# Two transformer blocks with experts: the last stage's first two batches gated and added by VectorE, one power for two norms, new orders

## What was changed

In the expert stage `turn_back` comes one step later and directly behind the next `turn_rows`, and the first `turn_rows` comes ahead of `columns23(0)`. In the last stage batches 0 and 1 are gated and added by VectorE from the gathered rows, each tile in two operations; from batch 2 on ScalarE weighs and GpSimd adds, in two places of its list. The powers of norm 3 of batch t and of norm 4 of batch t - 2 become one operation of 128x4. The fillers ahead of the stage go from 40 to 36 and those after the first projection from 13 to 10. The lists of all four engines get new orders, in which VectorE's `products_q` has lag 1 and TensorE's `fold_heads` stands next to the projections.

```diff
+        gated = 2
             def gather_experts1(t):
+                if t == gated:
+                    rsqrt_both(0)
                 gather_experts(t, 1)
-            def add_experts(t):
+            def add_first(t):
                 rows = X[:, bass.ts(t, TPB), :]
-                pool.wait_ge(C["weighed"], TPB * K * (t + 1))
+                if t < gated:
+                    return
+                if t == gated:
+                    pool.wait_ge(C["x2"], gated)
+                pool.wait_ge(C["weighed"], TPB * K * (t + 1 - gated))
                 pool.tensor_tensor(rows, rows, e[t % 4][:, :, 0, :], ALU.add).then_inc(C["x2_0"], 1)
-                pool.wait_ge(C["x2_0"], t + 1)
+
+            def add_second(t):
+                rows = X[:, bass.ts(t, TPB), :]
+                if t < gated:
+                    return
+                pool.wait_ge(C["x2_0"], TPB * gated + t + 1 - gated)
                 pool.tensor_tensor(rows, rows, e[t % 4][:, :, 1, :], ALU.add).then_inc(C["x2"], 1)
+            def rsqrt_both(t):
+                i = t % 2
+                norms = slice(0 if t < B else 1, 2 if t >= 2 else 1)
+                if t < B:
+                    pool.wait_ge(N3["veps"], t + 1)
+                    if t >= 2:
+                        pool.wait_ge(C["qke"], t - 1)
+                        pool.wait_ge(C["rks_std"], t - 1)
+                if t >= 2:
+                    pool.wait_ge(N4["veps"], t - 1)
+                if t >= 4:
+                    pool.wait_ge(C["y4"], t - 3)
+                pool.tensor_tensor(rstd_both[i][:, norms], veps_both[i][:, norms], neg_halves[:, norms], ALU.pow)\
+                    .then_inc(norms_done, 1)
...
             run_steps(B, [
-                (rsqrt4, 5), (finish, 9), (gather_experts1, 1), (gather_experts0, 0), (rsqrt3, 2), (add_experts, 1)])
+                (add_second, 2), (gather_experts0, 1), (gather_experts1, 0), (rsqrt3, 2), (rsqrt4, 4),
+                (finish, 8), (add_first, 1)])
...
             run_steps(B, [
-                (weigh_experts0, 0), (evac_y4, 4), (center3, 1), (squares3, 1), (variance3, 1), (evac_p, 2),
-                (weigh_experts1, 0), (keep_x3, 3), (center4, 3), (exps_qk0, 1), (squares4, 3), (variance4, 3),
-                (gate_mix, 4), (exps_qk1, 1), (evac_x2, 0), (apply4, 3), (evac_x3, 2)])
+                (exps_qk0, 2), (apply4, 4), (exps_qk1, 2), (weigh_experts1, 0), (gate_mix, 5), (evac_x3, 3),
+                (evac_y4, 4), (evac_x2, 1), (evac_p, 2), (keep_x3, 3), (center4, 3), (center3, 1), (squares4, 3),
+                (squares3, 1), (variance4, 3), (variance3, 1), (weigh_experts0, 0)])
...
             run_steps(NG, [
-                (keep_rows, 3), (next_weights1_lo, 1), (rest_hidden01, 1), (rest_x_after, 0), (keep_columns_after, 2),
+                (keep_rows, 4), (next_weights1_lo, 1), (rest_hidden01, 1), (rest_x_after, 0), (keep_columns_after, 2),
                 (rest_hidden2, 1), (next_weights_hi, 1), (rest_hidden3, 1), (next_weights2_lo, 1)])
...
+            def gate_tile(t, n):
+                tile = t * TPB + n
+                dve.wait_ge(e_in[t % 4 * TPB + n], 32)
+                dve.scalar_tensor_tensor(X[:, tile, :], e[t][:, n, 0, :], GW[:, 0, tile:tile + 1], X[:, tile, :],
+                                         ALU.mult, ALU.add).then_inc(C["x2_0"], 1)
+                dve.wait_ge(C["x2_0"], TPB * t + TPB - n)
+                ins = dve.scalar_tensor_tensor(X[:, tile, :], e[t][:, n, 1, :], GW[:, 1, tile:tile + 1], X[:, tile, :],
+                                               ALU.mult, ALU.add)
+                if n == 0:
+                    ins.then_inc(C["x2"], 1)
...
+            gate_tile(0, 1)
+            gate_tile(0, 0)
...
             run_steps(B, [
-                (products_q0, 2), (products_q1, 2), (products_kv, 1), (sums, 1), (maxima, 0), (gate_values, 5)])
+                (gate_values, 5), (products_q0, 1), (maxima, 0), (gate_second1, 0), (products_q1, 1), (products_kv0, 0),
+                (gate_second0, 0), (products_kv1, 0), (sums, 0), (norm_q0, 0), (norm_k, 0), (norm_q, 0)])
...
             columns01(0)
+            turn_rows(1)
             columns23(0)
             run_steps(NG, [
-                (hidden, 1), (turn_rows, 0), (columns23_after, 2), (columns01_after, 1), (turn_back, 2)])
+                (hidden, 1), (turn_rows_after, 0), (turn_back, 3), (columns23_after, 2), (columns01_after, 1)])
...
-            keep_clock(40)
+            keep_clock(36)
...
                 if t == 0:
-                    keep_clock(13)
+                    keep_clock(10)
...
             run_steps(B, [
-                (mix_rk, 4), (sum_channels0, 2), (turn_x2, 0), (sum_channels1, 2), (sum_heads0, 1), (turn_y4, 3),
-                (project_v, 0), (project_qk, 0), (sum_heads1, 1), (mix_values, 5), (turn_x3, 2), (fold_heads, 1)])
+                (mix_rk, 4), (sum_channels0, 2), (mix_values, 5), (sum_channels1, 2), (turn_y4, 3),
+                (sum_heads0, 1), (turn_x2, 0), (sum_heads1, 1), (turn_x3, 2), (project_v, 0), (fold_heads, 1),
+                (project_qk, 0)])
```

More of the change, by code:

```diff
@@ L198, in build @@
         spare_c = sb("spare_c", [P, 1])
+        veps_both = two("veps_both", [P, 2, TPB])
+        rstd_both = two("rstd_both", [P, 2, TPB])
         square_sum4 = two("square_sum4", [P, TPB])
@@ L218, in build @@
         N2 = {n: sem("a2_" + n) for n in norm_names.split()}
-        norm_names = "squares0 squares veps nmean rstd nmr"
+        norm_names = "squares0 squares veps nmean nmr"
         N3 = {n: sem("c1_" + n) for n in norm_names.split()}
         N4 = {n: sem("c2_" + n) for n in norm_names.split()}
+        norms_done = sem("norms_done")
         xn_stored = [sem(f"xn_stored{i}") for i in range(2)]
@@ L262, in columns_bank @@
             return bank[1 if t % 2 else 6]
+        neg_halves = neg_half[:].unsqueeze(1).to_broadcast([P, 2, TPB])
         def outer_kv(i, n):
@@ L447, in rsqrt3 @@
-            def rsqrt3(t):
[L448 to L454, removed]
+                if t < gated:
+                    return
+                if t == gated:
+                    pool.wait_ge(C["x2"], gated)
@@ L456, in rsqrt4 @@
+            def rsqrt3(t):
+                if t >= 1:
+                    rsqrt_both(t)
             def rsqrt4(t):
                 i = t % 2
-                pool.wait_ge(N4["veps"], t + 1)
+                if t + 2 >= B:
+                    rsqrt_both(t + 2)
+                pool.wait_ge(norms_done, t + 3)
                 if t >= 2:
                     pool.wait_ge(C["y4"], t - 1)
-                pool.tensor_tensor(norm2["rstd"][i][:], norm2["veps"][i][:], neg_half[:], ALU.pow)\
-                    .then_inc(N4["rstd"], 1)
@@ L463, in rsqrt4 @@
-                pool.wait_ge(N4["rstd"], t + 1)
-                pool.tensor_tensor(norm2["nmr"][i][:], norm2["nmean"][i][:], norm2["rstd"][i][:], ALU.mult)\
+                pool.wait_ge(N4["nmean"], t + 1)
+                pool.tensor_tensor(norm2["nmr"][i][:], norm2["nmean"][i][:], rstd_both[i][:, 1], ALU.mult)\
                     .then_inc(N4["nmr"], 1)
@@ L619, in squares, with variance @@
                         .then_inc(norm["squares0" if n == 0 else "squares"], 1)
-            def variance(t, nb, norm, square_sums):
-                i = t % 2
+            def variance(t, which, norm, square_sums):
                 act.wait_ge(norm["squares"], t + 1)
+                used = t - 1 if which == 0 else t + 1
                 if t >= 2:
-                    act.wait_ge(norm["rstd"], t - 1)
-                act.activation(nb["veps"][i][:], square_sums[i][:], ACT.Copy, bias=EPS, scale=1.0 / D)\
+                    act.wait_ge(norms_done, used)
+                act.activation(veps_both[t % 2][:, which], square_sums[t % 2][:], ACT.Copy, bias=EPS, scale=1.0 / D)\
                     .then_inc(norm["veps"], 1)
@@ L636, in weigh_experts0 @@
             def weigh_experts0(t):
-                weigh_experts(t, 0)
+                if t == gated:
+                    weigh_experts(t, 1)
+                if t >= gated:
+                    weigh_experts(t, 0)
             def weigh_experts1(t):
-                weigh_experts(t, 1)
+                if t > gated:
+                    weigh_experts(t, 1)
             def evac_x2(t):
@@ L656, in variance3 @@
             def variance3(t):
-                variance(t, norm1, N3, square_sum3)
+                variance(t, 0, N3, square_sum3)
             def exps_qk(t, n):
@@ L665, in exps_qk @@
                 act.wait_ge(C["qk"], t + 1)
-                act.wait_ge(N3["rstd"], t + 1)
-                act.activation(qke[i][:, n, :], qk[i][:, n, :], ACT.Exp, scale=norm1["rstd"][i][:, n:n + 1])\
+                act.wait_ge(norms_done, t + 1)
+                act.activation(qke[i][:, n, :], qk[i][:, n, :], ACT.Exp, scale=rstd_both[i][:, 0, n:n + 1])\
                     .then_inc(C["qke" if n else "qke0"], 1)
@@ L700, in variance4 @@
             def variance4(t):
```

(48 more changed lines are left out.)

## The computation

```python
x = x + attention0(layernorm(x))          # linear attention inside a row's batch
x = x + experts(layernorm(x))             # 8 experts, top 2 per row, sorted rows cut into 8 equal chunks
x = x + attention1(layernorm(x))          # per row: 16 heads x 8, softmax over K's heads and Q's channels
x = x + ffn1(layernorm(x))                # r = sigmoid(xr Wr), k = relu(xk Wk)^2, r * (k Wv); xk, xr mix in the row before
# experts: h = gelu(chunk @ W1[e]); eo = h @ W2[e]; out[row] += eo * softmax(top-2 logits)
# attention1: tv[d,e] = sum_h softmax_h(K)[h,d] V[h,e]; out[h,e] = sum_d softmax_d(Q)[h,d] tv[d,e]
```

## Where the time went without the edit

| what | value |
|---|---|
| median of three runs | 394.43 us (393.32 to 394.52) |
| the profiled execution | 394.15 us, span 392.4 us |
| busy over the span | TensorE 92%, VectorE 79%, ScalarE 69%, GpSimd 61% |
| 190 to 200 us (experts), busy us of 10.00 | TensorE 10.00, VectorE 8.66, ScalarE 8.44, GpSimd 4.26 |
| 225 to 235 us (last stage begins), busy us of 10.00 | TensorE 8.14 at granted clock 0.66, VectorE 3.41, ScalarE 3.82, GpSimd 8.53 |
| 285 to 305 us, busy us of 20.00 | TensorE 20.00, VectorE 19.24, ScalarE 17.59, GpSimd 16.93 |
| 325 to 345 us, busy us of 20.00 | TensorE 19.74, VectorE 18.72, ScalarE 15.59, GpSimd 16.64 |
| one gather of 128 rows, GpSimd | 977 ns mean, 0.30 us idle ahead of most |
| power of 128x2, sum of 128x256, product of 128x2, GpSimd | 0.70, 0.73, 0.20 us |
| chain that ended last, whole span | TensorE 72%, VectorE 8%, GpSimd 7%, issue 6%, ScalarE 3% |

### Its profile

How to read it: one execution, slowest core, us unless ns; L and a number is a source line. 1 busy time by engine, 2 the same in 40 slices (tenths; PEclk the granted TensorE clock), 3 DMA queues, 4 the chain that set the end, 5 groups by cost and what they waited for, 6 DMA issues and landing times.

```text
span 392.4 us, 7662 instructions
## 1 busy us (share of the span) xinstructions
PE 360.6 (92%) x2317; PEld 303.3 (77%) x2317; DVE 308.7 (79%) x729; ACT 271.3 (69%) x790; POOL 239.5 (61%) x379
## 2 busy tenths in 40 slices
PE   7899999687979999999999887899999999999971
PEld 3689999546557888888887357799999999989961
DVE  2799998789448988888886039999999999989910
ACT  3579898540068787878786145789888888877660
POOL 7357673530477767676700688788888888874241
PEclk9999999857799999999999969999999999999997
DMA  5012211130212433444211111111111111110011
GB/s 161 28 44 68 72 38 42 43 120 0 74 55 74 136 119 100 144 129 140 86 52 54 60 35 41 34 33 31 28 41 42 42 54 49 41 43 22 15 42 40
DMA packets 16089, 24.23 MB, mean 62 GB/s; under 512 B 3504, under 2 KB 9904, under 8 KB 16048
## 3 DMA queue, kind: packets, MB, share of 16 engines
q1 hardware_dynamic: 11952, 15.35, 11.6%
q0 software_dynamic: 4096, 8.40, 7.6%
HBM read 15.34 MB, written 8.39 MB: 60 GB/s over the span
## 4 chain that ended last, share of the span: by engine, by line
PE 72%; DVE 8%; POOL 7%; issue 6%; ACT 3%; DMA 1%; POOLq 0%; SPq 0%; DVEq 0%; ACTq 0%
PE psum L1391 15%; PE psum L1371 4%; PE psum L1283 4%; PE psum L1266 4%; PE psum L1268 4%; PE psum L1285 4%; PE psum L1284 3%; PE psum L1267 3%; PE psum L1121 3%; PE psum L1384 2%; PE psum L1164 2%; PE psum L1127 2%; PE psum L1450 2%; PE psum L1410 2%; POOL rstd L377 2%
## 5 line engine op out<-in xcount | busy, mean ns | idle before, releaser
L415 POOL DMA_INDIRECT xg<-xn_dram,SIDX x64 | 67.9, 1061 | 45.8 <-DVE SIDX L883 19.6
L429 POOL DMA_INDIRECT e<-eo_dram,EIDX x64 | 62.5, 977 | 39.0 <-DMA eo_dram<-eo 22.1
L1391 PE MATMUL psum<-ident,p 128*128 128x128 f32 x512 | 64.0, 273 | 0.0
L1391 PEld LDWEIGHTS psum<-ident,p 128*128 128x128 f32 x512 | 57.9, 141 | 1.8
L956 DVE TENSOR_TENSOR hlo<-h,hhi 128x512 fp32r<-128x512 f32 x60 | 41.4, 690 | 13.4 <-ACT hhi L594 13.0
L592 ACT ACTIVATE h<-psum 128x512 f32<-128x512 f32 x60 | 35.4, 589 | 15.4 <-PE psum L1268 10.2
L1089 DVE TENSOR_TENSOR p<-qn,psum 128x1024 f32<-128x1024 f32 x32 | 37.6, 1218 | 4.5 <-PE psum L1410 4.4
L1055 DVE TENSOR_TENSOR p<-qke,psum 128x1024 f32<-128x1024 f32 x32 | 38.1, 1215 | 2.9 <-ACT qke L667 2.8
L594 ACT ACTIVATE hhi<-h 128x512 fp32r<-128x512 f32 x60 | 37.9, 632 | 1.9
L1127 PE MATMUL psum<-ones,before 128*128 128x512 bf16 x113 | 33.0, 446 | 3.4 <-POOL before L351 2.8
L633 ACT ACTIVATE e<-e,GW 128x128 f32<-128x128 f32 x64 | 22.0, 395 | 13.7 <-DMA e<-eo_dram,EIDX 13.3
(11 more groups left out here) (208 smaller groups left out, 1018.9 us busy)
## 6 DMA issues: line engine op xcount, KB each, us to landing
eo_dram<-eo SPq DMA_DIRECT2D x15, 256.0 KB, 2.1
X<-x SPq DMA_DIRECT2D x16, 128.0 KB, 2.2
xn_dram<-xm SPq DMA_DIRECT2D x16, 128.0 KB, 1.7
W1s<-w SPq DMA_DIRECT2D x8, 256.0 KB
W2s<-w SPq DMA_DIRECT2D x8, 256.0 KB
out<-fin SPq DMA_DIRECT2D x16, 128.0 KB, 1.7
xg<-xn_dram,SIDX POOLq DMA_INDIRECT x64, 2.6
e<-eo_dram,EIDX POOLq DMA_INDIRECT x64, 2.5
```

What stands on the lines that cost most here:

```text
L415: pool.indirect_dma_start(xg[i][:, j, :], None, xn_dram, bass.IndirectOffsetOnAxis(ap=SIDX[:, t * G + j:t * G + j + 1], axis=0))\
L429: pool.indirect_dma_start(e[t % 4][:, n, c, :], None, eo_dram, bass.IndirectOffsetOnAxis(ap=EIDX[:, j:j + 1], axis=0))\
L1391: ins = pe.matmul(dst, part, ident[:], start=(j == 0), stop=(j == len(parts) - 1), is_transpose=True)
```

## On the chip

Change in run time: -1.6%.

The changed kernel takes 388.58 us (387.83 to 389.44) against 394.48 us of the kernel before, measured beside it: a ratio of 0.9838, 95% interval 0.9801 to 0.9875 (the quotient of the two medians, 0.9850, lies inside it). The profiled execution has a span of 386.1 us in place of 392.4.

A forecast was written before the change was run, and what follows sets the result against it. The prediction took TensorE to set the pace in the last stage, with GpSimd nearly full in later steps. Its terms, 1.9 + 0.7 + 2.8 + 0.3 = 5.7 us, led from 394.43 to 388.7 us, range 385.0 to 393.8.

The forecast's parts named there:

- The first batch comes earlier: Last stage's entry: VectorE gates and adds batch 0, ready near 224.8 instead of 226.67 us; about 1.9 us won.
- Fewer fillers ahead of the second batch: Last stage's entry: three fewer of 13 fillers holding TensorE are worth 1.0 us, counted as 0.7 us.
- the first two terms: Last stage's entry: batch 0 ready earlier, 1.9 us, and three fewer fillers ahead of the second batch, 0.7 us.
- GpSimd's full list sets the later steps: Last stage's later steps: nearly full GpSimd sets when x2 and y4 are ready; 0.4 us in seven steps, 2.8 us.
- the four sums that VectorE takes over: Last stage: four sums of 0.73 us taken from GpSimd, part of the later steps' 2.8 us.
- a small gain: GpSimd in the later steps: joining the powers, as two columns take 0.70 us where a product of two takes 0.20.
- the later place of y4's turn in ScalarE's order: Last stage's later steps: y4 turned a step later by ScalarE, part of the 2.8 us.
- Expert turns side by side: Expert turns: TensorE has no gap there, and four turns cost what they would alone; 0.3 us.
- The ring of VectorE, TensorE and GpSimd: Last stage: second products behind the fold, exponentials awaiting joint power; 0.6 us in 14 steps, 397.1 us; slower by over 0.3%: 0.16.

## Afterwards

### Why the prediction was right

The prediction was 388.7 us, and 388.58 us was measured. The main cause is in the last stage, at two places. At its entry, batch 0's first channel sum (TensorE's products that add x and the second attention products) comes 4.40 us earlier after VectorE's last copy of expert results, 21.77 us in place of 26.17. And the eleven steps from batch 3 to batch 14 take 95.48 us in place of 98.87, 3.39 us less, for the most part because GpSimd's list of work now fits into TensorE's step. The sum agreed with the result closer than its terms did: the two gains were larger than forecast by 2.4 us, two losses that the sum did not hold took 1.88, and that these nearly cancel is luck.

*The first batch comes earlier, 1.9 us.* Right. TensorE's first turn of x2 (batch 0's rows with the experts' results added) starts 10.54 us after the last copy in place of 12.30, 1.76 us earlier, and VectorE's gating operations took 0.35 to 0.37 us each where 0.3 was estimated. With the gating given back to ScalarE and GpSimd in the changed kernel, that turn was at 12.31 us again.

*Fewer fillers ahead of the second batch, 0.7 us.* Here the prediction had mis-sized its term: it took the fillers' length at half clock as given and counted three of them, and put down nothing for the clock itself or for GpSimd's first power. In the changed kernel the ten fillers end 1.24 us before VectorE's products for the first heads are there, so they set nothing any more; three fewer were not tried by themselves. The entry brought 4.40 us where the first two terms have 2.6. It can be split along one path, from one trace of each kernel. With all the change but VectorE's gating, and with TensorE still at half its clock (0.50) for the first projections, the first channel sum comes 1.70 us earlier than before: that is the rest of the change, above all the new orders, in which GpSimd's first power stands behind eight gathers in place of ten and VectorE takes the second products a step earlier. Adding the gating while eight fewer fillers keep the half clock brings 1.33 us more. Full clock at the first projections brings the last 1.37 us. The three are not independent: VectorE's gating alone in the old kernel gained nothing (a ratio of 0.9977, 0.9947 to 1.0006), since the clock then fell at 234 us instead and the late steps stayed slow, and ten more fillers alone in the old kernel gained nothing either (1.0025, 0.9992 to 1.0058).

With eight fillers fewer TensorE idled for 3.41 us and the granted clock of the next stretch was 0.62 in place of 1.00. That the clock falls after TensorE was kept idle, and is granted again while it works, is what the Trainium skill says in "TensorE: Matmul & The Clock Gate", Part 1. The trace agrees here; with VectorE's gating alone in the old kernel the clock also fell, near 234 us, and the gaps ahead of that fall were no longer than 1.50 us.

*GpSimd's full list sets the later steps, 2.8 us.* The mechanism was right, and 3.39 us were measured. In the old kernel the final sum cut to a column, 0.53 us less for GpSimd in each step, took the slow steps from 9.16 to 8.75 us, and the eleven steps from 98.87 to 96.30. But the prediction named the wrong source of relief. It counted the four sums that VectorE takes over; in the old orders these alone left the late steps at 9.15 us, and in the new orders the steps kept 8.68 us without them. What holds the steps is what comes off GpSimd in every one: the joint power takes 1.04 us where two took 0.73 and 0.70, and the new orders no longer leave it waiting between its two powers, where it waited about 0.2 us for ScalarE's variance. With the powers apart but the new orders kept, GpSimd went round in 8.81 us with no wait for another engine, and the steps from batch 3 to 14 took 96.47 us: so 0.99 of the 3.39 us belong to the joint power, which the prediction had called a small gain, and the other 2.40 to the new orders, given the gating. Not all of that is GpSimd's. The steps that were not slow took 8.74 us before, with less work for GpSimd too, and take 8.68 now: 0.06 us in each of eleven, 0.7 us in all, that the prediction did not count. TensorE's new order is the likely reason; neither it nor the later place of y4's turn in ScalarE's order, which the prediction named, was tried by itself.

That GpSimd is the slower place for such sums is in the Trainium skill, "GPSIMD Engine Reference", section 3.1, which has it about twice as slow as VectorE in elementwise work. Here a sum of 128x256 took GpSimd 0.73 us, and VectorE 0.41 us for an operation of that size.

*Expert turns side by side, 0.3 us.* Nothing came of it: from the first expert product to the last copy it is 107.47 us in place of 107.31. The early turn started the first whole group 1.50 us earlier after the first expert product, and the late turns gave it back, waiting for VectorE's copies 0.57 us once and 1.26 us at the last group but one. The traces show this; it was not tried by itself.

*The ring of VectorE, TensorE and GpSimd as the way to the other side.* The prediction feared that VectorE's second products, now directly behind TensorE's fold of the same batch, would cost 0.6 us in each of 14 steps. The ring is there, but only in the first steps: batches 0 to 3 take 1.04 us more than before, 0.91 of it from batch 1 to batch 2 (9.76 us in place of 8.85), and the chain of waits runs through VectorE there, from the fold to the second products to the next maxima. Chain of the kernel after:

```profile
250.84 0.45 PE psum L1468 x4
251.29 0.41 PE psum L1494 x4
251.72 0.96 DVE p L1167
252.86 0.42 DVE qmax L1091
...
254.27 1.14 DVE p L1167
255.45 1.20 PE psum L1475 x9
```

From batch 3 to batch 14 TensorE has its other products to do meanwhile, and the chain is TensorE's alone.

*What the prediction left out:* the end of the kernel, from batch 14's channel sum on, is 0.84 us longer. The traces show where, though it was not tried by itself. In TensorE's new order an earlier batch's value product of ffn1 (`mix_values`) stands between a batch's two channel sums, so the last batch's second sum starts 1.43 us behind the first (367.12 less 365.69) in place of 0.98 (373.58 less 372.60), and its last norm comes 0.45 us later; the step from batch 14 to 15 takes 7.45 us in place of 7.22, and ScalarE's new order brings the last turned y4 another 0.15 us later. With the first steps these are the 1.88 us that the larger gains gave back.

### What to carry to other kernels

When an engine off the critical path is nearly full, count its work per step against the step of the engine that sets the pace: what comes off it in every step counts (0.53 us off GpSimd turned 9.16 us steps into 8.75), while what comes off it once is a lead that the steps use up (four sums gone, and the late steps still took 9.15 us). Size a gain at the start of a stage with the clock as one of its terms, and look for where the clock goes afterwards: a filled gap can move the half clock to a later gap rather than remove it. A product put later or between two others can cost nothing in the middle of a stage and show at its end, where no other work is left to hide it (1.26 us at the last expert groups here, 0.45 us at the last batch).

### What was not expected of the hardware

The half clock wanders. With ten fillers more it was gone from 226 to 230 us (1.00 in place of 0.56), and 0.70 and 0.65 stood in two later stretches; with the final sum cut, and with VectorE's gating alone, a spell also came in the last 20 us (0.66 from 378 to 382 us, and 0.67 from 382 to 386 us), where the profiled execution of the kernel before has 1.00. From 222 to 262 us the kernel after shows 1.00 throughout although TensorE is not busier there than in some stretches before a fall (2.00 us of the 4 from 222 to 226, where the kernel with gating alone had 2.44 from 230 to 234, just before its fall); what decides it was not settled. Executions of one kernel differ in it too: 23 executions of the kernel before had mean granted clocks from 0.950 to 0.970 and times from 393.02 to 398.25 us, the longest two at 0.950 and 0.953. So a difference of a few tenths of a per cent needs the stretches of the trace, free of such spells, beside the whole time.

A power of twice the columns costs GpSimd less than two powers: 128x2 takes 0.70 to 0.73 us in the mean, and 128x4 takes 1.04 us.
